# Small constants on ScalarE's DMA queue, and a tile's exponential, front transposes and first scan moved into the up products two tiles back

**Trace summary.** The page is one execution under the profiler, slowest core; times in us unless marked ns, Lnnn a source line. Parts: engine busy times, 40 slices in busy tenths (PEclk is TensorE's granted clock), DMA queues, the critical chain, the costliest instruction groups (busy, mean ns, idle before and its releaser), DMA issues.

```text
span 100.2 us, 1367 instructions; the slowest of 8 cores (99.2 to 100.2 us)
## 1 busy us (share of the span) xinstructions
PE 84.4 (84%) x435; PEld 65.0 (65%) x435; DVE 67.2 (67%) x167; ACT 59.7 (60%) x118; POOL 13.5 (13%) x32
## 2 busy tenths in 40 slices
PE   0099986899986997689999697999996989999960
PEld 0079985779973552289975234999652369998840
DVE  5633999789799987076997875489937643733220
ACT  5098685996939600916369593483999993341100
POOL 3100101840020004000100210023000233200000
PEclk9999999999999999999999999999999999999999
DMA  2999999979206830003000000201930059970002
GB/s 95 148 302 282 295 343 333 351 221 204 43 0 147 254 125 0 0 0 111 0 0 0 0 0 0 87 17 37 199 79 0 0 118 199 262 162 2 0 0 105
DMA packets 3452, 11.32 MB, mean 113 GB/s; under 512 B 411, under 2 KB 566, under 8 KB 3446
## 3 DMA queue, kind: packets, MB, share of 16 engines
q1 hardware_dynamic: 2834, 8.09, 26.3%
q0 software_dynamic: 576, 3.15, 15.5%
q10 hardware_dynamic: 36, 0.01, 0.0%
HBM read 7.04 MB, written 1.05 MB: 81 GB/s over the span
## 4 chain that ended last, share of the span: by engine, by line
PE 47%; DVE 25%; ACT 12%; issue 6%; DMA 4%; POOL 3%; SPq 0%; DVEq 0%; ACTq 0%; POOLq 0%
PE down_ps L288 8%; PE down_ps L295 7%; PE down_ps L303 7%; PE up_ps L344 6%; PE front_ps L233 4%; DVE nd L683 4%; DMA sm<-smalls 4%; DVE xs L712 3%; DVE bn L717 3%; DVE recip L704 3%; PE hT_ps L317 3%; POOL rs L905 2%; DVE nd L702 2%; DVE nd L706 2%; ACT nd L450 2%
## 5 line engine op out<-in xcount | busy, mean ns | idle before, releaser
L344 PE MATMUL up_ps<-wu_raw,h_all 128*128 128x512 f32 x54 | 25.1, 592 | 0.0
L228 PE MATMUL up_ps<-sm 128*128 128x128 f32 x90 | 11.7, 290 | 4.8 <-DMA sm<-smalls 4.8
L228 PEld LDWEIGHTS up_ps<-sm 128*128 128x128 f32 x90 | 11.3, 205 | 4.8 <-DMA sm<-smalls 4.8
L344 PEld LDWEIGHTS up_ps<-wu_raw,h_all 128*128 128x128 f32 x54 | 9.6, 190 | 7.3 <-issue 7.2
L288 PE MATMUL down_ps<-wd_hi,n_hi 128*128 128x384 f32 (+1 forms) x48 | 11.1, 353 | 1.5 <-ACT n_hi L469 1.3
L303 PE MATMUL down_ps<-wd_lo,n_hi 128*128 128x384 f32 (+1 forms) x48 | 11.4, 345 | 0.0
L683 DVE TENSOR_TENSOR_SCAN nd<-decay_row,nd 128x516 f32<-128x516 f32 x8 | 9.8, 1230 | 2.0 <-ACT nd L450 1.7
L480 ACT ACTIVATE act_h<-down_ps 128x384 f32<-128x384 f32 x12 | 5.9, 492 | 8.8 <-DVE lg L742 6.1
L288 PEld LDWEIGHTS down_ps<-wd_hi,n_hi 128*128 128x128 f32 x48 | 8.3, 188 | 3.7 <-issue 3.7
L295 PE MATMUL down_ps<-wd_hi,n_lo 128*128 128x384 f32 (+1 forms) x48 | 10.5, 340 | 0.0
L295 PEld LDWEIGHTS down_ps<-wd_hi,n_lo 128*128 128x128 f32 x48 | 8.5, 188 | 0.0
(11 more groups left out here) (96 smaller groups left out, 139.8 us busy)
## 6 DMA issues: line engine op xcount, KB each, us to landing
wu_raw<-w_up SPq DMA_DIRECT2D x3, 768.0 KB, 13.3
wu_lo<-wu_raw POOLq DMA_DIRECT2D x3, 768.0 KB, 6.9
wd_raw<-w_down SPq DMA_DIRECT2D x2, 768.0 KB, 10.4
xs<-x SPq DMA_DIRECT2D x4, 256.0 KB, 5.5
cv<-ctx SPq DMA_DIRECT2D x4, 256.0 KB, 5.8
out<-xs SPq DMA_DIRECT2D x4, 256.0 KB, 2.6
wd_raw<-w_down SPq DMA_DIRECT2D x1, 784.0 KB, 7.6
wd_lo<-wd_raw POOLq DMA_DIRECT2D x1, 768.0 KB, 6.2
```

The source lines that it names most:

```text
L228: nc.tensor.matmul(up_ps[:, 0:P], ident, ident, start=True, stop=True)
L344: mm = nc.tensor.matmul(up_ps[:, :], h_all[:, i, :], wu_raw[:, i, :], start=(i == 0), stop=(i == NH - 1))
```

**Old kernel.**

| what | value |
|---|---|
| time, median of 3 runs | 101.72 us (101.5 to 101.78) |
| the profiled execution's own time | 102.01 us |
| span of its slowest core (the others 99.2 to 100.2) | 100.2 us |
| TensorE busy | 84.4 us (84%) |
| VectorE busy | 67.2 us (67%) |
| ScalarE busy | 59.7 us (60%) |
| GpSimd busy | 13.5 us (13%) |
| granted TensorE clock | 1.00 of full speed in every 10 us stretch |
| chain that ended last, by engine | PE 47%, DVE 25%, ACT 12%, issue 6%, DMA 4%, POOL 3% |

**Task.**

```python
# x: 16 x 256 x 512, ctx: 16 x 256 x 512, fp32
x = x + tanh(g_xattn) * wkv(time_decay, time_first, k=layernorm(x), v=ctx)   # recurrence over the 256 positions
n = layernorm(x)
probs = softmax(n @ gate_w.T)                    # 8 experts, top 2, renormalised -> combine
h = gelu(einsum('td,ebd->teb', n, wd) + bd) * combine      # 8 experts of width 128
shared = gelu(n @ ws_d.T + bs_d) @ ws_u.T + bs_u           # a ninth, always on
x = x + tanh(g_ffn) * (einsum('teb,edb->td', h, wu) + combine @ bu + shared)
```

**Patch.** The load of the constants `sm` is issued on ScalarE's DMA queue instead of second on SyncE's, and `load_x(2)` goes ahead of two weight loads. The placing of the down biases moves from ScalarE's queue to GpSimd's. The small exponentials stand ahead of `exp_k(0)`. From tile 2 on, `exp_k`, `transpose_front`, `scan_copy` and the first scan of a tile are done in the up products two tiles back, so the front transposes leave the down products; the table load after `exp_k` stands ahead of `shares_copy` and `h_out`. One of the weightings (`scale(0, 1)`) goes to ScalarE as three activations. The `y` and `normed` transposes move by one up product for some tiles. The warm-up products before the first transposes are 8 instead of 4.

```diff
 SPLIT_UP = 3
+Y_AFTER, NORM_AFTER = [6, 5, 5], [9, 8, 8]
 EPS = 1e-5
...
             load_x(0)
-            sp.dma_start(sm[:, :], smalls).then_inc(small_in, 16)
             load_ctx(0)
...
             load_down(0)
+            load_x(2)
+            load_down(2)
+            load_down(1)
             sp.dma_start(bu_raw[:, :], bias_up).then_inc(bu_in, 16)
-            load_down(2)
-            load_x(2)
-            load_down(1)
             load_ctx(2)
...
                     front_part(0, half, 1)
-                for half in range(2):
                     pe.wait_ge(pv_done, half + 1)
...
-            def transpose_front(t, half):
-                pe.wait_ge(nd_done, NC * (t - 1) + 2 * half + 2)
+            def transpose_front(t):
                 pe.wait_ge(pv_done, parts_to(t))
-                front_part(t, half, 1)
-                front_part(t, half, 0).then_inc(pT_done, 1)
+                for half in range(2):
+                    pe.wait_ge(nd_done, NC * (t - 1) + 2 * half + 2)
+                    front_part(t, half, 1)
+                    front_part(t, half, 0).then_inc(pT_done, 1)
...
                 j = NG * t + g
-                pe.wait_ge(scale_done, j + 1)
+                if (t, g) == (0, 1):
+                    pe.wait_ge(scale_act_done, 1)
+                else:
+                    pe.wait_ge(scale_done, j + 1 if j < 1 else j)
                 if j >= 2:
...
             pe.wait_ge(small_in, 16)
-            keep_warm(4)
+            keep_warm(8)
             transpose_first()
...
             down_low(0, 0)
-            transpose_front(1, 0)
-            transpose_front(1, 1)
+            transpose_front(1)
             down_low(0, 1)
...
             transpose_h(0, 1)
-            for i in range(PER_G):
-                up_plain(0, i)
-            transpose_shares(0)
-            transpose_h(0, 2)
-            up_plain(0, 3)
-            up_plain(0, 4)
-            transpose_y(1)
-            for i in range(5, 8):
-                up_plain(0, i)
-            transpose_normed(1)
-            up_plain(0, 8)
-            for t in range(1, NT):
-                for g in range(NG):
-                    if g == 1 and t + 1 < NT:
-                        transpose_front(t + 1, 0)
-                        transpose_front(t + 1, 1)
-                    down_high(t, g)
-                    down_low(t, g)
-                transpose_h(t, 1)
+            for t in range(NT):
+                if t >= 1:
+                    for g in range(NG):
+                        down_high(t, g)
+                        down_low(t, g)
+                    transpose_h(t, 1)
                 if t < SPLIT_UP:
...
                     transpose_h(t, 2)
-                    up_plain(t, 3)
-                    up_plain(t, 4)
+                    for i in range(3, Y_AFTER[t]):
+                        up_plain(t, i)
                     transpose_y(t + 1)
-                    for i in range(5, 8):
+                    up_plain(t, Y_AFTER[t])
+                    if t + 2 < NT:
+                        transpose_front(t + 2)
+                    for i in range(Y_AFTER[t] + 1, NORM_AFTER[t]):
                         up_plain(t, i)
                     transpose_normed(t + 1)
-                    up_plain(t, 8)
+                    for i in range(NORM_AFTER[t], NH):
+                        up_plain(t, i)
                 else:
...
                     transpose_h(t, 2)
-                    if t + 1 < NT:
-                        transpose_y(t + 1)
                     up(t, 1)
-                    if t + 1 < NT:
-                        transpose_normed(t + 1)
                     up(t, 2)
...
-            def place_bias(k, half, ready):
-                act.wait_ge(ready, 1)
-                nc.scalar.dma_start(bd[k:k + 1, NE:].rearrange("o (n b) -> o n b", b=BOT).bitcast(F32),
-                                    half[:, :].bitcast(F32)).then_inc(bd_done, 16)
+            def scale_h(t, g):
+                j = NG * t + g
+                act.wait_ge(gelu_done, j + 1)
+                act.wait_ge(gate_step, GS * t + GS)
+                for i in range(PER_G):
+                    e = PER_G * g + i
+                    last = nc.scalar.activation(act_h[:, g, i, :], act_h[:, g, i, :], ACT.Copy,
+                                                scale=share[:, t, e:e + 1])
+                last.then_inc(scale_act_done, 1)
...
+            nc.scalar.dma_start(sm[:, :], smalls).then_inc(small_in, 16)
             nc.scalar.preload_act_table_set(EXP_TANH)
...
             nc.scalar.preload_act_table_set(LN_EXP)
+            nc.scalar.activation(rate[:, :], sm[:, O_TD:O_TD + NC], ACT.Exp).then_inc(decay_step, 1)
+            act.wait_ge(decay_step, 1)
+            nc.scalar.activation(decay[:, :], rate[:, :], ACT.Exp, scale=-1.0).then_inc(decay_step, 1)
             exp_k(0)
-            nc.scalar.activation(rate[:, :], sm[:, O_TD:O_TD + NC], ACT.Exp).then_inc(decay_step, 1)
             act.wait_ge(u_split, 2)
             nc.scalar.activation(s_old[:, :], s_old[:, :], ACT.Exp, scale=-1.0).then_inc(scales_done, 1)
-            act.wait_ge(decay_step, 1)
-            nc.scalar.activation(decay[:, :], rate[:, :], ACT.Exp, scale=-1.0).then_inc(decay_step, 1)
             nc.scalar.activation(s_new[:, :], s_new[:, :], ACT.Exp).then_inc(scales_done, 1)
...
             down_high(0, 1)
-            act.wait_ge(bd_zero, 1)
-            place_bias(0, bd_hi, bd_hi_done)
-            place_bias(1, bd_lo, bd_lo_done)
-            act.wait_ge(bu_in, 16)
-            act.wait_ge(bu_zero, 1)
-            nc.scalar.activation(bu[0:KB, :], bu_raw[:, :], ACT.Copy).then_inc(bu_hi_done, 1)
             down_high(2, 0)
...
             nc.scalar.preload_act_table_set(GELU_TANH)
+            act.wait_ge(bu_in, 16)
+            act.wait_ge(bu_zero, 1)
+            nc.scalar.activation(bu[0:KB, :], bu_raw[:, :], ACT.Copy).then_inc(bu_hi_done, 1)
             scan_copy(1, 0)
...
             gelu(0, 1)
+            scale_h(0, 1)
             h_out(0, 0)
...
             reciprocals(1, 1)
+            exp_k(2)
+            nc.scalar.preload_act_table_set(GELU_TANH)
             shares_copy(0)
             h_out(0, 2)
-            exp_k(2)
-            nc.scalar.preload_act_table_set(GELU_TANH)
+            scan_copy(2, 0)
+            scan_copy(2, 1)
             norm_hi(1)
...
             gate_tanh(1)
-            scan_copy(2, 0)
-            scan_copy(2, 1)
             gelu(1, 1)
+            up_high(0)
             h_out(1, 0)
...
             reciprocals(2, 1)
-            up_high(0)
+            exp_k(3)
+            nc.scalar.preload_act_table_set(GELU_TANH)
             shares_copy(1)
             h_out(1, 2)
-            exp_k(3)
-            nc.scalar.preload_act_table_set(GELU_TANH)
             up_negate(0)
+            scan_copy(3, 0)
+            scan_copy(3, 1)
             norm_hi(2)
...
             gate_tanh(2)
-            scan_copy(3, 0)
-            scan_copy(3, 1)
             up_negate(2)
             gelu(2, 1)
+            up_high(3)
             h_out(2, 0)
-            up_high(3)
             gelu(2, 2)
...
             reciprocals(3, 1)
+            nc.scalar.preload_act_table_set(GELU_TANH)
             up_negate(3)
...
             h_out(2, 2)
-            nc.scalar.preload_act_table_set(GELU_TANH)
             up_high(4)
...
             up_negate(5)
+            norm_hi(3)
             for i in range(6, NH):
                 up_high(i)
-            norm_hi(3)
             for i in range(6, NH):
...
             shift1(0)
-            dve.wait_ge(tanh_done, 1)
-            for k, f in enumerate((-1.0, 0.5)):
-                V.tensor_scalar(tg[:, k:k + 1], th2[:, k:k + 1], f, None, ALU.mult).then_inc(tg_done, 1)
             weigh_ctx(0)
+            measure1(1)
             scan(0, 0)
...
             present(0, 1)
+            dve.wait_ge(tanh_done, 1)
+            for k, f in enumerate((-1.0, 0.5)):
+                V.tensor_scalar(tg[:, k:k + 1], th2[:, k:k + 1], f, None, ALU.mult).then_inc(tg_done, 1)
             quotient(0, 0)
             quotient(0, 1)
-            measure1(1)
+            measure1(2)
             residual(0)
...
             merge1(1)
+            merge1(2)
             norm(0)
...
             norm_lo(0)
+            weigh_ctx(1)
             down_low(0, 2)
             down_low(0, 3)
-            weigh_ctx(1)
             for c in range(NC):
...
             present(1, 0)
-            scale(0, 1)
+            shift1(2)
             scan(1, 1)
...
             quotient(1, 1)
-            measure1(2)
+            weigh_ctx(2)
             residual(1)
             stats2(1)
-            merge1(2)
             norm(1)
-            shift1(2)
+            carry(2)
+            scan(2, 0)
             norm_lo(1)
-            weigh_ctx(2)
-            finish(0)
+            present(2, 0)
+            measure1(3)
+            merge1(3)
             routing(1)
...
             scale(1, 0)
```

(47 more changed lines are left out.)

**After the run.** Change in run time: -1.3%.

The changed kernel takes 100.35 us (100.05 to 101.11, 4 runs), the kernel before 101.75 us beside it (101.5 to 101.78); the ratio is 0.987, with a 95% interval of 0.985 to 0.990. It is faster by 1.4 us. The profiled execution took 100.3 us, with a span of 98.5 us on its slowest core (96.7 to 98.5).

A forecast was written before the change was run, and what follows sets the result against it. TensorE was taken to bound the middle, with gaps waiting for VectorE and ScalarE. Gains of 0.8 + 0.9 + 1.0 + 0.5 = 3.2 us gave 98.5 us; the prediction was 98.6 us, between 97.5 and 100.6.

The forecast's parts named there:

- the start: Before the first scan: constants issued earlier bring the first exponential and scan forward, a net gain of 0.5 us.
- Middle tiles: Tiles 1 and 2: 0.87 us of front transposes move to where TensorE idles, gaining 0.8 and 0.9 us.
- the end of tile 0: Exponential and table load leave their place ahead of tile 1's down products; half is given back, gaining 1.0 us.
- The start of y "should hardly move": In the tiles: y hangs on gelu, table load, Ln and Exp, which stay, so its start hardly moves.
- at the start everything waits for the constants: Kernel start: constants land at 4.78 us after 3.61 us; issued earlier, they bring the first exponential and scan forward.
- eat a part: Kernel start: 16 slow warm-up instructions instead of 8 take part of the earlier constants' gain, leaving 0.5 us net.
- The rival: Three tiles: context weighting (0.7 us) and a scan fall on the chain, moved copies delay the high part; 102.6 us; slower 0.07.

**Why the prediction went wrong: the middle was right, the start had the wrong sign.**

**Where the time went.** A gain of 3.1 us was forecast and 1.4 us was measured. The time of 100.35 us lies inside the stated range, near its slow end. The reordering of the middle is worth 3.2 us: with the start put back the kernel took 98.59 us where the kernel before took 101.79. The new start gives about 1.2 us of that back (ratio 0.980 against 0.968 at a clock of 1.00), and is the main cause of the missing gain. The lower granted clock took the rest. In the profiled execution it cost 0.5 us: the slowest core took 98.5 us with it, and the slowest core at the full clock 98.0. From the same kernel measured again with the clock at 1.00 (ratio 0.980 against 0.987) it would be 0.8 us, but the three executions with such a fall took 100.3 to 101.11 us and the one without it 100.05. So 3.2 less 1.2 less 0.5 to 0.8 is 1.2 to 1.5 us, where 1.4 was measured.

**Middle tiles: mechanism right, size a little low.** The prediction put 0.8 us on tile 1, 0.9 on tile 2 and 1.0 on the end of tile 0; measured 1.09, 1.24 and 0.91 us. Moving 0.87 us of front transposes from the down products to behind y cost almost nothing there: from y to the next down product tile 1 took 5.38 us before (57.39 to 62.77) and 5.42 us after (55.47 to 60.89). The added transposes fill what was a wait for the norm.

**The start of y "should hardly move": wrong by 0.3 to 0.4 us a tile.** Counted from the tile's first down product and less the front transposes that left, y came 0.27 us earlier in tile 1 and 0.38 us in tile 2. In tile 1 two small statistics between the two quotients left the chain. Before, in the chain of waits:

```profile
55.37 0.43 DVE nd L706
55.80 0.10 DVE mv L647
55.92 0.15 DVE ve L649
56.08 0.34 DVE nd L702
```

In tile 2 the weight copy on ScalarE (line 521) no longer stands ahead of the last gelu. The timelines of ScalarE before and then after:

```profile
70.34 0.49 ACT L493 ACTIVATE h_all<-hT_ps 128x384 f32<-128x384 f32 x1 [1.57 <-PE hT_ps L317]
70.73 0.62 ACT L521 ACTIVATE wu_hi<-wu_raw 128x512 fp32r<-128x512 f32 x1
71.25 0.48 ACT L480 ACTIVATE act_h<-down_ps 128x384 f32<-128x384 f32 x1
```

```profile
67.59 0.49 ACT L483 ACTIVATE h_all<-hT_ps 128x384 f32<-128x384 f32 x1 [1.05 <-PE hT_ps L321]
68.11 0.49 ACT L470 ACTIVATE act_h<-down_ps 128x384 f32<-128x384 f32 x1
```

**The start, forecast as a gain of 0.5 us: the failed step, wrong in sign.** It was measured as a loss of about 1.2 us. It held two errors.

The first was "at the start everything waits for the constants", so that "issued earlier they bring the first exponential and scan forward". The exponential needs the constants and a table load, and also x with its statistics. In the profiled execution of the kernel before it began 2.04 us after the first statistics of x on six of the 8 cores, whenever the constants came; only cores 4 and 5 waited for the constants, and core 4 was the slowest, whose chain the prediction read. Putting only the constants on ScalarE's queue did not make them land earlier (first use at 4.44 us by median over the cores, 3.95 without) and made x land later (first statistics at 4.24 instead of 3.57 us), and cost 0.8 us (ratio 0.976 against 0.968, on two chips). All eight profiled executions agree. On the core where x was latest its statistics began at 3.92 to 4.14 us in the four with the constants on SyncE's queue, and at 4.70 to 5.12 us in the four with them on ScalarE's. That the two transfers then share the engines is the likely reason, but no run isolates it. That two issuing engines run on the same 16 DMA engines, so that issuing on both saves issue time alone, is what the Trainium skill says in DMA: Bandwidth & Descriptors, section "Issuing engines are not separate DMA queues"; these runs agree in that the constants, issued 0.45 us earlier, were first used about 0.5 us later.

The second was that 16 slow warm-up instructions instead of 8 "eat a part". On the slowest cores they ate more than the whole. In the changed kernel they took 3.79 us from the constants' landing and ended at 8.02 us, while the exponential had begun at 6.08 us. With 4 products instead of 8 the changed kernel measured a ratio of 0.974 instead of 0.980 (on another chip), and 8 products in the kernel before cost 0.9 us. The trace of the kernel before had the numbers: its first 8 instructions took 2.07 us, so 16 take about 4.1. With the constants issued 0.45 us earlier and the prediction's own 3.61 us to land, they end, by estimate, at 8.5 us, later than the 6.97 us at which the transposes began before. In fact the loss differed by core: with 8 products in the kernel before, the transposes that follow took 0.11 us an instruction on four cores, whose first down product was at 20.48 to 20.80 us, and 0.21 us on the other four, where it was at 21.51 to 21.96 us, against 21.22 at the latest before. The order of the small exponentials and the first transposes is worth about 0.2 us the other way, which the intervals do not settle.

**The clock, not foreseen.** In 3 of 4 executions of the first measurement two neighbouring cores (4 and 5, or 2 and 3) had a granted clock of 0.966 to 0.971 over the span, where the others had 0.997 or more. In the profiled one of them cores 4 and 5 ran most of the last tile at 0.81, between the two levels of 1.2 and 2.4 GHz, and took 19.6 us for it instead of 18.2; the slowest core sets the time. Such a state, 13/16 of the fast level, is described by the Trainium skill in TensorE: Matmul & The Clock Gate, section "Seeing it yourself", for a whole die; the trace here shows it for two of a die's four cores. It did not come in 10 executions of the kernel before with its gaps filled (TensorE 90% busy), in 5 of the same changed kernel measured again, or in 4 with the longer warm-up in the kernel before. What brings it is open.

**The rival** had the context weighting and the scan falling on the chain in three tiles, for 102.6 us. That time did not come: no middle stage grew. In tile 0 the weighting of the next tile's context does stand on the chain after, ahead of six low parts of the weights on VectorE, and that stage still got 0.91 us shorter:

```profile
23.02 0.69 DVE cv L655
23.71 2.83 DVE wd_lo L759 x6
```

**What to carry to other kernels.**

A part of the change that is cheap and far from its main idea deserves its own sum: here a 3.2 us gain lost 1.2 us to two lines at the start. Before calling a load the thing that everything waits for, look at all cores and not only at the slowest: here the exponential waited for x on six of 8. Before moving a load to another queue, ask which transfer it will then race, and give the lead to the one with the longest chain behind it. Warm-up work placed ahead of the first real product should end before that product's input is ready, on the slowest core.

**What the runs showed of the hardware.**

- In the changed kernel small products up to about 8 us took 0.24 us an instruction (16 in 3.79 us), and after 8.9 us 0.115 us (52 in 5.97 us), although the profile gives a granted clock of 1.00 for both stretches. When the fast pace came differed by core and execution, in the same kernel too: with 8 warm-up products in the kernel before it was there at 7.0 to 7.4 us on four cores, and on the other four the transposes still took 0.21 us each, up to 9.1 to 9.5 us.
- A granted clock of 0.81 appeared within a kernel at 83 us on two neighbouring cores. Such a pair showed in 3 of 4 executions of the first measurement and in none of 5 when the kernel was measured again.
- With the constants on ScalarE's queue the cores' first use of them spread from 3.7 to 5.05 us; the median start of the first down product moved by 0.6 us, the time by 0.8.
